# Gated cross-attention and adapter block: the opening without rotation tables, and low weight halves made by an adding transfer

**Trace summary.** The page is one execution under the profiler, slowest core; times in us unless marked ns, Lnnn a source line. Parts: engine busy times, 40 slices in busy tenths (PEclk is TensorE's granted clock), DMA queues, the critical chain, the costliest instruction groups (busy, mean ns, idle before and its releaser), DMA issues.

```text
span 483.9 us, 8517 instructions
## 1 busy us (share of the span) xinstructions
PE 435.1 (90%) x2678; PEld 329.0 (68%) x2678; DVE 390.4 (81%) x1137; ACT 151.5 (31%) x287; POOL 124.1 (26%) x128
## 2 busy tenths in 40 slices
PE   0146778999999999999999999999999999999997
PEld 0134248857896579748886689757984888558875
DVE  5979988989897989888997989798978883686062
ACT  0452521371026301360136202540237013610320
POOL 3473653040313122031214031212213111402100
PEclk9999898999999999999999999999999999999999
DMA  6775263200531044301530054103510153001001
GB/s 211 312 159 198 96 154 93 71 10 15 134 112 56 0 96 121 99 0 43 148 113 12 0 126 134 56 0 80 139 45 1 41 121 102 1 2 39 5 1 43
DMA packets 23445, 38.59 MB, mean 80 GB/s; under 512 B 4672, under 2 KB 11968, under 8 KB 23424
## 3 DMA queue, kind: packets, MB, share of 16 engines
q1 hardware_dynamic: 21888, 33.74, 25.3%
q10 hardware_dynamic: 1152, 4.19, 2.3%
q0 software_dynamic: 384, 0.39, 0.4%
HBM read 18.25 MB, written 4.19 MB: 46 GB/s over the span
## 4 chain that ended last, share of the span: by engine, by line
PE 37%; issue 23%; DVE 22%; ACT 7%; POOL 3%; SPq 3%; DMA 2%; DVEq 0%; PEldq 0%; PEld 0%; ACTq 0%; POOLq 0%
PE bank L426 15%; PE acc L426 14%; ACT probs L707 5%; PE bank L452 4%; POOL r_rms L1156 2%; PE bank L477 2%; DVE probs L879 2%; SPq L231 2%; DVE vecs L910 2%; ACT spread L755 1%; SPq L226 1%; DMA vecs<-in_kw 1%; DVE u_lo L957 1%; POOL probs L1147 1%; DMA k_stack<-roped 1%
## 5 line engine op out<-in xcount | busy, mean ns | idle before, releaser
L879 DVE CUSTOM_DVE_ANT_0 probs<-bank,const 128x128 f32<-128x128 f32 (+1 forms) x256 | 73.3, 351 | 8.9 <-PE bank L452 8.1
L1147 POOL TENSOR_SCALAR_AFFINE_SELECT probs<-probs 128x512 f32<-128x512 f32 x64 | 46.1, 755 | 93.8 <-ACT probs L707 93.7
L707 ACT ACTIVATE probs<-bank 128x512 f32<-128x512 f32 x96 | 49.1, 634 | 24.8 <-PE bank L513 24.8
L1156 POOL TENSOR_TENSOR r_rms<-r_rms,minus_half 128x1 f32<-128x1 f32 x16 | 21.5, 1346 | 128.6 <-DVE r_rms L993 128.6
L731 ACT ACTIVATE probs<-bank 128x512 f32<-128x512 f32 x32 | 19.1, 598 | 95.2 <-PE bank L426 95.2
L452 PE MATMUL bank<-k_stack,q_stack 96*128 96x256 f32 x256 | 41.5, 308 | 7.5 <-PEq L448 6.5
L452 PEld LDWEIGHTS bank<-k_stack,q_stack 96*128 96x128 f32 x256 | 37.2, 210 | 10.2 <-PEq L448 7.5
L426 PE MATMUL bank<-yT_hi,w_a_hi 128*128 128x256 f32 x256 | 41.7, 286 | 1.1 <-DVE maxima L879 1.1
L426 PE MATMUL bank<-yT_hi,w_a_lo 128*128 128x256 f32 x256 | 41.0, 282 | 0.0
L426 PE MATMUL bank<-yT_lo,w_a_hi 128*128 128x256 f32 x256 | 40.6, 281 | 0.0
L793 ACT CAST yT_hi<-bank 128x512 fp32r<-128x512 f32 x16 | 9.4, 588 | 97.9 <-PE bank L437 97.9
(11 more groups left out here) (129 smaller groups left out, 827.1 us busy)
## 6 DMA issues: line engine op xcount, KB each, us to landing
q_stack<-vecs SPq DMA_DIRECT2D x96, 128.0 KB, 2.3
x_next<-in_x SPq DMA_DIRECT2D x8, 512.0 KB, 3.5
x_res<-in_x SPq DMA_DIRECT2D x8, 512.0 KB, 3.4
out<-x_out SPq DMA_DIRECT2D x16, 256.0 KB, 2.1
k_stack<-roped SPq DMA_DIRECT2D x84, 32.0 KB, 1.9
probs<-in_weights ACTq DMA_DIRECT2D x3, 512.0 KB, 8.7
ctx_next<-in_ctx SPq DMA_DIRECT2D x8, 128.0 KB, 2.1
in_yT<-in_weights ACTq DMA_DIRECT2D x2, 512.0 KB, 6.9
```

Of the source, the lines that this page charges most:

```text
L707: nc.scalar.activation(to, bank("st", u)[:, :], ACT.Exp).then_inc(S["exp_done"], 1)
L879: dve.tensor_tensor_reduce(slot, ps[:, k * SEQ:k * SEQ + keys], mask[:, 2 * P - keys:2 * P], 1.0, LOWEST, ALU.add, ALU.max, maxima[:, t * ...
L1147: pool.affine_select(out=block_, in_=block_, compare_op=ALU.is_ge, fill=0.0, base=0, pattern=[[0, GROUP], [1, P]], channel_multiplier=-1). ...
L1156: pool.tensor_tensor(r_rms[:, t:t + 1], r_rms[:, t:t + 1], minus_half[:, 0:1], ALU.pow).then_inc(S["y_rooted"], 1)
```

**Old kernel.**

| | before |
|---|---|
| time, median of 3 | 485.95 us |
| the profiled execution: time, span | 485.69 us, 483.9 us |
| TensorE matmul busy | 435.1 us (90%) |
| VectorE busy | 390.4 us (81%) |
| ScalarE busy | 151.5 us (31%) |
| GpSimd busy | 124.1 us (26%) |
| moved by DMA | 38.59 MB |

**Reference program.**

```python
def attention(q, k, v, q_norm_w, k_norm_w, w_out):     # q = layernorm(x); k = v = ctx (256 x 128)
    q = rms_norm(q, q_norm_w)                          # 16 heads of 32
    k = rms_norm(k, k_norm_w)                          # 4 key heads of 32
    q = q * cos + rotate_half(q) * sin
    k = k * cos + rotate_half(k) * sin
    scores = einsum('bgnqd,bgkd->bgnqk', qg, k) / sqrt(32)
    attn = softmax(where(causal, scores, -1e30))
    return einsum('bgnqk,bgkd->bgnqd', attn, v) @ w_out.T

def ffn(x, A, B, W, bias):
    vecs = einsum('arh,bsh->bsar', A, x)
    idx = top_k(norm(vecs), 4)
    routes = one_hot(idx).sum(-2) / 4
    v = einsum('bsa,bsar->bsr', routes, vecs)
    return x @ W.T + bias + einsum('bsa,ajr,bsr->bsj', routes, B, v)

x = x + tanh(g_xattn) * attention(layernorm(x), ctx, ctx, ...)
x = x + tanh(g_ffn) * ffn(layernorm(x), A, B, W, bias)
```

**Modification.** The step "NX" and the step "ANX" get orders of their own; the steps from batch 1 on keep theirs, except for the form of the rotation.

- No tables: the queries are multiplied by the norm weight as the mean is subtracted, then by root and cosine or sine in one instruction each; the keys by root and norm weight, then by the cosines and sines. The table of cosines and sines and the norm weights stay in places of their own.
- In both steps the keys are rotated first, then the queries. In "ANX" the low halves of keys and queries are made between the quotients of the attention.
- Staging places are gone: each of the four weights is loaded whole into the place that its low half will take. The low half of the output weight is still subtracted, by VectorE. For the other three, ScalarE writes the high half and then, over the loaded weight, the negated high half; a transfer issued by GpSimd reads the weight from memory once more and adds it there.
- The first queries are stacked by two queues, and ScalarE's queue loads the norm weights, the rotation constants and the other constants.
- `wait(eng, name, batch)` is written out as `eng.wait_ge(S[name], due(name, batch))` everywhere; that alone changes no instruction. The high and low halves of the keys move from `roped` to `k_norm` and `k_rope`.

```diff
-        w_lo = {k: sb(f"w_{k}_lo", s, F32R) for k, s in w_shape.items()}
+        w_in, w_lo = {}, {}
+        for k, s in w_shape.items():
+            at = (nc.sbuf_base + 31) // 32 * 32
+            w_in[k] = sb(f"w_{k}_in", s)
+            w_lo[k] = nc.alloc_sbuf_tensor_at(f"w_{k}_lo", [P, *s], F32R, offset=at)
...
-        q_cos = sb("q_cos", [TILES, DIM])
-        q_sin = sb("q_sin", [TILES, DIM])
-        k_cos = sb("k_cos", [TILES, CTX])
-        k_sin = sb("k_sin", [TILES, CTX])
+        qw_b = sb("qw_b", [DIM])
+        kw_b = sb("kw_b", [CTX])
+        trig = sb("trig", [2, TILES, HD])
+        cos, sin = trig[:, 0, :, :], trig[:, 1, :, :]
...
-        k_hi, k_lo = roped[:, 0, 0:SEQ], roped[:, 0, SEQ:2 * SEQ]
+        k_hi, k_lo = (k[:, :, :].rearrange("p t c -> p (t c)") for k in (k_norm, k_rope))
...
-        stage = [x_out[:, :, :].rearrange("p a b -> p (a b)"),
-                 spread[:, :, :].rearrange("p a b -> p (a b)").bitcast(F32),
-                 *(nc.alloc_sbuf_tensor_at(f"in_yT_{k}", [P, PIECE], F32, offset=y_arena + 4 * PIECE * k)[:, :]
-                   for k in range(2)),
-                 *(probs1[:, g, :, :].rearrange("p k c -> p (k c)") for g in range(1, KV)),
-                 x_res[:, :, :].rearrange("p a b -> p (a b)")]
...
-        def split_lo(eng, c):
-
-            s = c % len(stage)
-            eng.wait_ge(S["w_hi_done"], c + 1)
-            ins = eng.tensor_tensor(w_part(w_lo, c), stage[s], w_part(w_hi, c).bitcast(F32), ALU.subtract)
-            if c == X_OUT_LAST:
-                ins.then_inc(S["x_out_free"], 32)
-            else:
-                ins.then_inc(S["w_lo_by_pool" if c in LO_BY_POOL else "w_lo_by_dve"], 1)
...
+        def load_weights(eng, name):
+
+            eng.dma_start(in_pieces(w_in[name]), pieces(name)).then_inc(S[f"w_{name}_loaded"], 16)
+
+        def pieces(name):
+
+            cs = [c for c, (of, _) in enumerate(W_PIECES) if of == name]
+            return a["weights"][cs[0]:cs[-1] + 1].rearrange("c p e -> p c e")
...
-        def tables(eng, name, heads, w, to_cos, to_sin):
-
-            cos, sin = (trig[:, k * TILES * HD:(k + 1) * TILES * HD] for k in range(2))
-            hd = HD // 2
-            halves_of = lambda ap, s: ap.rearrange("p (h s d) -> p h s d", h=heads, s=2)[:, :, s, :]
-            eng.wait_ge(S["trig_loaded"], 16)
-            eng.wait_ge(S["vectors_loaded"], 32)
-            for t in range(TILES):
-                for s in range(2):
-                    wide = lambda ap: ap[:, t * HD + s * hd:t * HD + (s + 1) * hd].unsqueeze(1).broadcast_to(
-                        [P, heads, hd])
-                    for to, of, table in ((to_cos, s, cos), (to_sin, 1 - s, sin)):
-                        eng.tensor_tensor(halves_of(to[:, t, :], s), halves_of(w, of), wide(table), ALU.mult
-                                          ).then_inc(S[name], 1)
...
+                    sp.wait_ge(S["q_step"], due("q_step", 0, 5))
+                    load_rows(1)
+                    sp.wait_ge(S["k_step"], due("k_step", 0, 2))
+                    load_ctx(1)
+                    sp.wait_ge(S["k_lo_ready"], due("k_lo_ready", 0))
+                    sp.wait_ge(S["q_lo_ready"], due("q_lo_ready", 0))
+                    for g in (0, 2):
+                        stack_queries(sp, g)
+                    load_values(0)
+                    load_res(0)
+                    return
...
+                    pe.wait_ge(S["w_a_added"], 16)
+                    pe.wait_ge(S["w_w_added"], 16)
                     pe.wait_ge(S["expand_ready"], 1)
+                    pe.wait_ge(S["constants"], 1)
                 if F:
+                    pe.wait_ge(S["w_b_added"], 16)
...
+            def minus_hi(c):
+                act.wait_ge(S["w_hi_done"], c + 1)
+                nc.scalar.mul(w_part(w_lo, c), w_part(w_hi, c).bitcast(F32), -1.0
+                              ).then_inc(S[f"w_{W_PIECES[c][0]}_negated"], 1)
...
+                    act.dma_start(qw_b[:, :], a["qw"].broadcast_to([P, DIM])).then_inc(S["vectors_loaded"], 16)
+                    act.dma_start(trig[:, :, :].rearrange("p a t d -> p (a t d)"),
+                                  a["const"][:, CONST_COLS["cos"][0]:CONST_COLS["sin"][1]]
+                                  ).then_inc(S["trig_loaded"], 16)
+                    act.dma_start(kw_b[:, :], a["kw"].broadcast_to([P, CTX])).then_inc(S["vectors_loaded"], 16)
+                    act.dma_start(const[:, :], a["const"][:, 0:N_KEPT]).then_inc(S["const_loaded"], 16)
                     act.wait_ge(S["const_loaded"], 16)
-                    for c in range(len(stage)):
-                        load_weights(act, c)
-                    for c in range(3):
+                    load_weights(act, "o")
+                    load_weights(act, "a")
+                    act.wait_ge(S["gates_loaded"], 48)
+                    nc.scalar.activation(gates[:, :], gates[:, :], ACT.Tanh).then_inc(S["gated"], 1)
+                    high_keys()
+                    high_queries(0)
+                    split_hi(0)
+                    high_queries(1)
+                    split_hi(1)
+                    act.wait_ge(S["k_lo_ready"], due("k_lo_ready", 0))
+                    act.wait_ge(S["q_lo_ready"], due("q_lo_ready", 0))
+                    for g in (1, 3):
+                        stack_queries(act, g)
+                    load_weights(act, "w")
+                    load_weights(act, "b")
+                    for c in range(2, 6):
                         split_hi(c)
+                        minus_hi(c)
+                    return
...
+                    for c in range(6, 8):
                         split_hi(c)
+                        minus_hi(c)
+                    for u in range(12):
+                        exponentials(u)
+                    high_keys()
+                    high_queries(0)
+                    quotient_hi(0)
+                    high_queries(1)
+                    quotient_hi(1)
+                    for c in range(8, 11):
+                        split_hi(c)
+                    high_y(0)
+                    split_hi(11)
+                    high_y(1)
+                    for c in range(8, 12):
+                        minus_hi(c)
+                    return
...
-                    dve.tensor_scalar(normed, x_next[:, t, :], aggr[:, t, 0:1], rms[:, 0, t:t + 1],
-                                      ALU.subtract, ALU.mult).then_inc(S["q_step"], 1)
-                    wait(dve, "q_step", n, 4 * t + 1)
+                        dve.wait_ge(S["rooted"], due("rooted", n))
+                    if behind:
+                        dve.wait_ge(S[behind], due(behind, n))
+                    dve.wait_ge(S["q_step"], due("q_step", n, 4 * t + 1))
                     for s in range(2):
-                        dve.tensor_tensor(halves(product, s), halves(normed, 1 - s), halves(q_sin[:, t, :], s),
-                                          ALU.mult).then_inc(S["q_step"], 1)
+                        turn = sin[:, t, s * HD // 2:(s + 1) * HD // 2].unsqueeze(1).broadcast_to([P, HEADS, HD // 2])
+                        dve.scalar_tensor_tensor(out=halves(product, s), in0=halves(normed, 1 - s), scalar=scale,
+                                                 in1=turn, op0=ALU.mult, op1=ALU.mult).then_inc(S["q_step"], 1)
...
+            def rotate_keys(n, behind="q_roped"):
+
                 did, settle = chain(dve, "k_step", n)
+                by_head = lambda ap: ap.rearrange("p t (h d) -> p t h d", h=KV)
+                half_of = lambda ap, s: ap.rearrange("p t (h s d) -> p t h s d", h=KV, s=2)[:, :, :, s, :]
+                turned = product[:, 0:TILES * CTX].rearrange("p (t c) -> p t c", t=TILES)
                 for t in range(TILES):
-                    did(dve.tensor_scalar(k_norm[:, t, :], ctx_next[:, t, :], rms[:, 1, t:t + 1], None, ALU.mult))
+                    did(dve.scalar_tensor_tensor(out=k_norm[:, t, :], in0=ctx_next[:, t, :], scalar=rms[:, 1, t:t + 1],
+                                                 in1=kw_b[:, :], op0=ALU.mult, op1=ALU.mult))
...
-                    tables(dve, "q_tables", HEADS, qw_b, q_cos, q_sin)
-                    dve.wait_ge(S["q_tables"], 4 * TILES)
+                    dve.wait_ge(S["vectors_loaded"], 32)
+                    dve.wait_ge(S["trig_loaded"], 16)
+                    dve.wait_ge(S["rooted"], due("rooted", n))
+                    rotate_keys(n, None)
+                    rotate_queries(n, 0, 0, False, "k_roped")
+                    rotate_queries(n, 0, 1, False)
+                    low_keys(n)
+                    rotate_queries(n, 1, 0, False)
+                    rotate_queries(n, 1, 1, False)
+                    low_queries(n, 0)
+                    low_queries(n, 1)
...
+                    rotate_keys(n, None)
+                    rotate_queries(n, 0, 0, True, "k_roped")
+                    rotate_queries(n, 0, 1, True)
+                    rotate_queries(n, 1, 0, True)
```

(142 more changed lines are left out.)

246 lines of the change are left out of this document (98 added, 148 removed).

**After the run.** Change in run time: +1.7%.

| | before | after |
|---|---|---|
| time, median of 4 | 485.5 us (484.21 to 486.34) | 494.37 us (493.42 to 495.05) |
| ratio | | 1.0173, 95% interval 1.0155 to 1.0190 |
| span of the profiled execution | 483.9 us | 491.7 us |
| TensorE / VectorE / ScalarE / GpSimd busy | 435.1 / 390.4 / 151.5 / 124.1 us | 438.2 / 386.1 / 161.7 / 106.0 us |
| moved by DMA | 38.59 MB | 43.83 MB |

What follows compares the result with a forecast made beforehand. The prediction took the TensorE to bound the kernel from the third step on, but not the opening, where the change acts. Savings of 16.2 us less costs of 4.5 gave about 11.7 us: 474.3 us, range 468.5 to 481.5.

Steps and rivals of the forecast that it cites:

- GpSimd's issue before the roots: Before the third step: GpSimd issues the large adding transfers ahead of the roots, a cost of 1 us.
- ScalarE's negations before the exponentials: Before the third step: ScalarE's negations stand ahead of the exponentials, a cost of 1 us.
- strongest way to a slower kernel: Third step waits over 12 us longer for slow 5 MB adding transfers, about 488 us; slower at all: 0.05.
- Two queues for the first queries: First step: two queues halve the 9.6 us of issuing queries, keys are stacked early; saves 2 us.
- The gain of the first step: First step: table products go, 3.6 us; scaling of the keys shrinks, 4.0; early keys and two queues, 2.
- The gain of the second step: Second step: three weight subtractions leave VectorE, 3.6 us; key product gives about 2; new order of low halves about 1.
- The longer forms of the rotation: VectorE, six steps: about 0.45 us more in each, mostly hidden, a cost of 0.5 us.
- The late order of the stack: Second batch's low queries come last, so its 24 stacking transfers end later against the third step, costing 2 us.
- the opening: Before the third step, VectorE busy 39.8 of 43 us from 32 to 75 us: savings of 16.2 us, nearly whole at the end.

**Why the prediction was wrong.**

The forecast was 474.3 us, 11.7 us faster; the kernel took 494.4, 8.4 us slower by the ratio.

**The main cause: the bytes of the adding transfers delay the small transfers on which the TensorE waits.** This is the step of the prediction that failed. Making the low weight halves by a second read of 5 MB was forecast to cost 1 us, for GpSimd's issue before the roots, and what its bytes do to other transfers was put at nothing. With all of the adding kept but its bytes (4 numbers of each partition instead of 8 or 16 KB) the kernel took 482.8 us, 0.6% under the kernel before; between the ratios, the bytes cost 11.2 us. The largest part is one event in the third step, the first with attention, adapter block and preparation together: a 32 KB transfer of keys, issued at 78.2 us behind a 2 MB adding transfer issued at 75.9 us, landed after 9.2 us where its like took 1.9. ScalarE waited for it before it freed a bank of products, and the TensorE stood 7.2 us. A second event is the 8 KB row of minus maxima in the second step: 5.8 us to land instead of 1.8. With the 2 MB transfer of the last weight issued only when the keys had landed, nothing else changed, the wait fell from 7.2 to 1.8 us and the kernel took 488.6 us.

ScalarE's wait is wider than its need: it overwrites the low halves of the queries (`vecs`), but waits for all 24 stacking transfers of the batch, those of the keys too, as one counter per group counts both. Part of the 7.2 us may be owed to that; no run has the narrower wait.

The 1 us that was forecast for GpSimd's issue, and another for ScalarE's negations before the exponentials, did not come about: the roots of the second step waited for VectorE, 1.6 us after that issue had ended, and the exponentials waited for the TensorE.

A standstill costs more than its length, by the clock. In the changed kernel the windows around it read (clock is the number behind the brackets, then DMA share and GB/s):

```profile
80.00:85.00 5.00, 0.90 (x8) 0.70 (x6) 3.37 (x19) 0.00 (x0) 0.00 (x0) 0.78 1.04 195
85.00:90.00 5.00, 1.88 (x9) 1.89 (x10) 2.20 (x9) 1.56 (x3) 0.00 (x0) 0.50 1.05 215
90.00:95.00 5.00, 5.00 (x32) 5.00 (x32) 1.82 (x13) 0.61 (x2) 0.00 (x0) 0.69 0.30 109
```

The TensorE worked 0.9 us of the first five, its granted clock fell to half, the 1.2 GHz level, and was back at full, 2.4 GHz, only in the course of the third window. Twenty-four products took 4.17 us behind the wait; the next twenty-four took 2.84, so the low clock added 1.3 us.

**The forecast's strongest way to a slower kernel named the right cause and the wrong victim.** It said that the third step would wait over 12 us longer for the added weights themselves. No wait of the TensorE for them stands in the changed kernel's trace; 15.3 us for the last one was in time. What was late were small transfers of other data. The Trainium skill, "DMA: Bandwidth & Descriptors", § Issuing engines are not separate DMA queues, says that transfers of the scalar, sync and gpsimd engines run on the same 16 DMA engines and interleave, whoever issued them. The trace agrees: a transfer of the sync queue landed late beside one of GpSimd's queue, with the DMA share at 1.04.

**Two queues for the first queries were forecast to halve the 9.6 us of their issue and, with the keys stacked early, to save 2 us.** The issue did shrink to 5.9 us, but it was not the limit. From the first issue to the first scores 7.5 us passed (20.96 to 28.44) where 4.8 had (25.64 to 30.47), with the DMA engines full:

```profile
20.00:24.00 4.00, 0.00 (x0) 0.00 (x0) 3.49 (x5) 1.09 (x2) 1.74 (x4) 1.00 1.09 309
24.00:28.00 4.00, 0.00 (x0) 0.00 (x0) 0.00 (x0) 0.00 (x0) 0.00 (x0) 1.00 1.06 238
```

This wait stayed (8.6 us) when the adding bytes were gone. That the two queues' queries shared the engines among themselves is a likely reason, but it was only argued: a run with one queue was not made. Small transfers of the keys, issued by GpSimd until 21.7 us and some 5 us each to landing, were under way too.

**The gain of the first step was oversized, 9.6 us where 2.4 are left.** It was 3.6 us for table products that go, 4.0 for the scaling of the keys and 2 for the queues. That the products go and the scaling shrinks from 4.6 to 0.6 us came true. But the first row statistics began at 6.0 us instead of 4.4, behind a later landing of the rows, the roots were there at 9.7 us instead of 8.1, the rotation of the queries grew, and the last low half of the queries waited 1.2 us for ScalarE. The low halves were done 4.7 us earlier than before, not 7.6; the transfers of the queries took 2.7 of that, so that the first scores began 2.0 us earlier, and the maxima ended at 38.4 us instead of 40.8.

**The gain of the second step came out near its forecast, without the adding bytes.** 6.6 us were forecast, from the weight subtractions that leave VectorE, the key product and the order of the low halves. From the end of the maxima to the root of the residual 29.4 us passed before, 24.4 without the adding bytes and 27.3 with them: 5.0 us gained, 2.9 taken back.

**The longer forms of the rotation were forecast at 0.45 us a step, mostly hidden, 0.5 us in all; they cost 3.1.** With the kernel before changed in this alone, the two waits that go with the forms included, the time was 488.95 us, ratio 1.0064 (1.0048 to 1.0081), and each step of the loop took 53.19 us instead of 52.86, the same as after the whole change. The instructions are 0.8 us a step longer, not 0.45, and 0.33 of the 0.8 reach the step's time: in a stretch where the TensorE is busy 99%, it still waits where VectorE frees its banks, and instructions put between two groups of maxima can be on the path. Of the 3.8 us between the two traced executions 2.0 were lost in the first three steps and 1.3 in four steps of the loop. The step behind the loop lost 1.2 us more, 0.7 of which came back in the next, and in it another effect stands: a sum of VectorE took 2.77 us beside GpSimd's addition, where it had taken 0.69 when the two began together. How much each gave there no run separates. The Trainium skill, "VectorE: DVE Perf Modes", § The perf-mode tier table, lists `tensor_scalar` on fp32 at twice the rate of `tensor_tensor`; the first instruction of the rotation went from the one-tensor form to one with two tensors and a scalar. The trace agrees in direction but not in a factor of two: for 128 x 512, `tensor_scalar` took 0.54 us, `tensor_tensor` 0.68 and the longer form 0.74. The measured ratio decides here.

**The late order of the stack**, the second batch's low queries made last so that their transfers end later against the third step, was given 2 us. With the adding bytes gone the TensorE's wait there is 1.3 us, so this term was about right.

Together: 11.2 us for the adding bytes (1.0173 less 0.9943, of 485.8) and 3.1 us for the longer forms stand against 8.4 us of loss. If the two simply add up, what is left of the opening is a gain of 5.9 us, where 14.2 had been forecast (16.2 less 2 for the late stack). That sum was not itself run.

**What to carry to other kernels.**

Moving work from an engine to a transfer is not free when small transfers on the critical path share the DMA engines: list the small transfers that something waits for, and ask which large one is in flight when each is issued, not only whether the large one arrives in time. Putting the large transfer off helps only as far as the next small one; two postponed transfers here recovered 6.0 of 11.2 us, between the ratios. And do not call a longer instruction hidden when it stands between the instructions that free another engine's buffers, even if the average busy share says that there is room: here 0.33 of 0.8 us came through in each step.

**What the runs showed of the hardware.**

A transfer that adds moved fewer bytes for the same busy DMA engines than a plain load. In the kernel after, a stretch with plain loads, beside small transfers of keys, and one with an adding transfer nearly alone filled the engines alike (share 1.01 and 1.06), at 391 and at 210 GB/s:

```profile
16.00:20.00 4.00, 1.22 (x5) 0.71 (x4) 2.89 (x5) 1.97 (x3) 4.00 (x9) 1.00 1.01 391
...
44.00:48.00 4.00, 2.15 (x5) 1.76 (x6) 3.66 (x6) 1.31 (x3) 0.64 (x1) 1.00 1.06 210
```

The issue to landing of 2 MB was 10.5 and 13.6 us for the two plain loads, 13.8 and 15.3 us for the two adding ones. The landing of a small transfer beside an adding one took three to five times as long as without (5.8 us for 1.8, 9.2 for 1.9), and it hit a transfer of another queue. Beside the last 2 us of a plain 2 MB load, with no adding transfer under way, the same 8 KB row landed in 2.2 us.

A sum of VectorE, 128 x 512 in fp32, took 0.69 us alone, 2.8 us when it began 0.1 to 0.5 us behind an addition of GpSimd, and 3.6 us in one run where it began 0.1 us ahead of one; in the one case where the two began at the same time it took 0.69 us, and GpSimd's addition 2.96 us instead of 2.4.
